# Layer 0's attention: scores two pairs ahead, a negated maximum, and a part of the stores on VectorE

**Profiler page.** The page is one execution under the profiler, slowest core; times in us unless marked ns, Lnnn a source line. Parts: engine busy times, 40 slices in busy tenths (PEclk is TensorE's granted clock), DMA queues, the critical chain, the costliest instruction groups (busy, mean ns, idle before and its releaser), DMA issues.

```text
span 1061.7 us, 19180 instructions
## 1 busy us (share of the span) xinstructions
PE 971.9 (92%) x6613; PEld 785.8 (74%) x6613; DVE 760.4 (72%) x1715; ACT 713.5 (67%) x1546; POOL 374.6 (35%) x509
## 2 busy tenths in 40 slices
PE   4689786468999999999999999999999999999977
PEld 2557564256888888888888888888888888888754
DVE  4887775765777777777767777777777777767775
ACT  3486777356777776776776777767767777777642
POOL 7951310353323344533223446232252632333000
PEclk9698989588999999999999999999999999999998
DMA  5000000412121121221211121222112211121000
GB/s 139 1 2 2 1 1 2 145 42 51 42 73 42 44 56 42 74 57 42 81 44 42 42 75 47 53 73 57 42 43 61 65 42 42 43 53 46 16 1 20
DMA packets 32900, 49.03 MB, mean 46 GB/s; under 512 B 5920, under 2 KB 26656, under 8 KB 32800
## 3 DMA queue, kind: packets, MB, share of 16 engines
q1 hardware_dynamic: 32800, 47.77, 17.0%
HBM read 12.49 MB, written 0.52 MB: 12 GB/s over the span
## 4 chain that ended last, share of the span: by engine, by line
PE 73%; DVE 3%; ACT 1%; issue 1%; DVEq 0%; ACTq 0%
PE PS L977 19%; PE PS L960 11%; PE PS L989 9%; PE PS L997 9%; PE PS L990 9%; PE PS L962 4%; PE PS L1006 3%; PE PS L902 2%; PE PS L904 2%; PE PS L903 2%; PE PS L939 1%; DVE negpart L1761 1%; PE PS L1062 1%; ACT PU L1290 1%; DVE PL L1773 0%
## 5 line engine op out<-in xcount | busy, mean ns | idle before, releaser
L1773 DVE TENSOR_TENSOR PL<-PS,PH 123x512 fp32r<-123x512 f32 (+1 forms) x416 | 283.9, 690 | 187.8 <-ACT PH L1300 185.2
L1300 ACT ACTIVATE PH<-PS 123x512 fp32r<-123x512 f32 (+1 forms) x416 | 246.1, 600 | 212.5 <-PE PS L977 212.5
L977 PEld LDWEIGHTS PS<-ident,PU 128*123 128x123 f32 (+1 forms) x1664 | 236.7, 185 | 53.1 <-issue 23.6
L977 PE MATMUL PS<-ident,PU 128*123 128x128 f32 (+1 forms) x1664 | 260.6, 279 | 2.1 <-ACT PU L1290 1.0
L1761 DVE TENSOR_REDUCE negpart<-PS 128x1 f32<-128x804 f32 x256 | 242.0, 986 | 6.9 <-PE PS L962 5.5
L1290 ACT ACTIVATE PU<-PS,negmax 128x804 f32<-128x804 f32 (+1 forms) x256 | 235.1, 928 | 11.1 <-DVE negmax L1764 11.0
L997 PE MATMUL PS<-PL,CNH 123*128 123x512 f32 (+1 forms) x416 | 192.3, 462 | 0.0
L960 PE MATMUL PS<-KN,QN 64*128 64x402 f32 x768 | 176.1, 362 | 1.1 <-issue 0.6
L568 POOL CAST KN<-K 128x402 fp32r<-128x402 f32 x128 | 67.2, 525 | 308.3 <-ACT K L1233 308.2
L962 PE MATMUL PS<-KX,QX 64*128 64x402 f32 x768 | 175.4, 361 | 0.0
L989 PE MATMUL PS<-PH,CNH 123*128 123x512 f32 (+1 forms) x416 | 169.9, 408 | 0.3 <-ACT OS L1306 0.3
(11 more groups left out here) (174 smaller groups left out, 1222.8 us busy)
## 6 DMA issues: line engine op xcount, KB each, us to landing
KX<-KN SPq DMA_DIRECT2D x128, 201.0 KB, 3.1
QX<-QN SPq DMA_DIRECT2D x64, 128.0 KB, 2.4
RAW<-in_ctxN SPq DMA_DIRECT2D x4, 832.0 KB, 4.6
RAW<-in_ctxT SPq DMA_DIRECT2D x4, 804.0 KB, 4.6
AT<-in_keys SPq DMA_DIRECT2D x2, 256.0 KB, 3.9
X<-in_x SPq DMA_DIRECT2D x1, 512.0 KB, 5.3
W<-in_w SPq DMA_DIRECT2D x2, 256.0 KB, 3.9
wkraw<-in_wk SPq DMA_DIRECT2D x1, 512.0 KB, 3.9
```

Source lines behind the costliest of these rows:

```text
L977: last = pe.transpose(PS[0:m, 4 + n % 2, u * P:(u + 1) * P], PU[:, i % 2, u, kt * TK:kt * TK + m], ident[:, :])
L1300: a.activation(PH[0:m, n % 2, :], PS[0:m, 4 + n % 2, :], ACT.Copy).then_inc(s_ph, 1)
L1773: v.tensor_tensor(PL[0:m, n % 2, :], PS[0:m, 4 + n % 2, :], PH[0:m, n % 2, :].bitcast(F32), ALU.subtract).then_inc(s_pl, 1)
```

**Old kernel.**

| | before |
|---|---|
| median of 3 runs | 1062.07 us (1059.28 to 1064.49) |
| profiled execution, its own time | 1063.48 us |
| span of its profile | 1061.7 us |
| mean granted TensorE clock | 0.955 |
| TensorE busy | 971.9 us (92%) |
| VectorE busy | 760.4 us (72%) |
| ScalarE busy | 713.5 us (67%) |
| GpSimd busy | 374.6 us (35%) |

**Reference program.**

```python
q = (x_q @ W_q.T).reshape(b, nq, H, HD)             # H = 16 heads of HD = 8
c_kv = x_kv @ W_kv_down.T
c_sel = c_kv[jnp.arange(b)[:, None, None], indices]  # 64 picks for each row
kv = (c_sel @ W_kv_up.T).reshape(b, nq, K, 2, H, HD)
k = kv[:, :, :, 0]
v = kv[:, :, :, 1]
scores = jnp.einsum('bqhd,bqkhd->bqkh', q, k) * SCALE
attn = jax.nn.softmax(scores, axis=2)
out = jnp.einsum('bqkh,bqkhd->bqhd', attn, v).reshape(b, nq, d)
return out @ W_out.T
```

**Change tried.** It does four things, all in layer 0's attention. TensorE issues the scores of pair n+2, no longer those of n+1, ahead of the turns of pair n. VectorE scales the scores by -SCALE0 and takes a minimum, which gives the negated maximum directly, and the separate negation is gone; the exponential takes its input with `scale=-1.0`. Pairs 2 and 6 of each tile are stored by VectorE, the other six by ScalarE. The logarithm of the next tile's counts is issued one pair earlier.

```diff
+        s_ptv = sem("l0_probsT_stored_vector")
...
+        def wait_stored(engine, n):
+            if n % 4 == 2:
+                engine.wait_ge(s_ptv, n // 4 + 1)
+            else:
+                engine.wait_ge(s_pts, n + 1 - (n + 2) // 4)
...
 def turn0(t, hp):
                 if n >= 2:
-                    pe.wait_ge(s_pts, n - 1)
+                    wait_stored(pe, n - 2)
...
 def out0(t, i):
-                pe.wait_ge(s_pts, 8 * t + 2 * i + 2)
+                wait_stored(pe, 8 * t + 2 * i)
+                wait_stored(pe, 8 * t + 2 * i + 1)
...
                     if t == hp == 0:
                         scores0(0, 0)
-                    if hp < 7:
-                        scores0(t, hp + 1)
+                        scores0(0, 1)
+                    if hp < 6:
+                        scores0(t, hp + 2)
                     elif t + 1 < NT:
-                        scores0(t + 1, 0)
+                        scores0(t + 1, hp - 6)
...
 def exps0(t, hp):
-                a.wait_ge(s_nb, n + 1)
+                a.wait_ge(s_t0, n + 1)
...
                     last = a.activation(P0[:, hp % 2, r, :], T0[:, hp % 2, r, :], ACT.Exp,
-                                        bias=nb0[:, h:h + 1], accum_out=sum0[:, u, h:h + 1])
+                                        scale=-1.0, bias=nb0[:, h:h + 1], accum_out=sum0[:, u, h:h + 1])
...
-                    if hp == 6 and t + 1 < NT:
+                    if hp == 5 and t + 1 < NT:
                         log_counts(t + 1)
...
-                    store0(t, hp)
+                    if hp % 4 != 2:
+                        store0(t, hp)
...
 def max0(t, hp):
-                                                  mask[:, t % 2, :], SCALE0, -3e38, ALU.add, ALU.max,
-                                                  mx0[:, 2 * hp + r:2 * hp + r + 1])
+                                                  mask[:, t % 2, :], -SCALE0, 3e38, ALU.add, ALU.min,
+                                                  nb0[:, 2 * hp + r:2 * hp + r + 1])
                 last.then_inc(s_t0, 1)
-                v.wait_ge(s_t0, n + 1)
-                v.tensor_scalar(nb0[:, 2 * hp:2 * hp + 2], mx0[:, 2 * hp:2 * hp + 2], -1.0, None,
-                                ALU.mult).then_inc(s_nb, 1)
+
+            def store0(t, hp):
+                n = 8 * t + hp
+                v.wait_ge(s_pt, n + 1)
+                if n >= 4:
+                    v.wait_ge(s_o0, n // 2 - 1)
+                v.tensor_copy(P0T[:, hp % 4, :, :, :].rearrange("p r k n -> p (r k n)"),
+                              PS[:, 2 + hp % 2, :]).then_inc(s_ptv, 1)
...
                     max0(t, hp)
...
+                    if hp % 4 == 0 and t + hp:
+                        store0(t + (hp - 2) // 8, (hp - 2) % 8)
...
+            store0(NT - 1, 6)
             spread_recip(NT - 1)
```

More of the change, by code:

```diff
@@ L248, in program @@
         s_qm = sem("masked_q_ready")
-        s_s0, s_t0, s_nb, s_p0, s_pt, s_pts, s_o0, s_rec, s_spr, s_rt, s_rts, s_on0, s_y0 = (
-            sem(n) for n in ("l0_scores", "l0_max", "l0_negmax", "l0_probs", "l0_probsT",
+        s_s0, s_t0, s_p0, s_pt, s_pts, s_o0, s_rec, s_spr, s_rt, s_rts, s_on0, s_y0 = (
+            sem(n) for n in ("l0_scores", "l0_max", "l0_probs", "l0_probsT",
                              "l0_probsT_stored", "l0_out", "l0_recip", "l0_recip_spread",
                              "l0_recip_turned", "l0_recip_stored", "l0_normed", "l0_proj"))
+        s_ptv = sem("l0_probsT_stored_vector")
         s_vz = sem("values_cleared")
@@ L1579, in tile_start @@
                 masked_q(v, t, 0).then_inc(g_qm, 1)
-                v.tensor_scalar(gbest[:, 1, :], mx0[:, :], 0.0, -3e38, ALU.mult, ALU.add)
+                v.tensor_scalar(gbest[:, 1, :], nb0[:, :], 0.0, -3e38, ALU.mult, ALU.add)
                 v.memset(gsum[:, :], 0.0).then_inc(g_step, 1)
```

**Forecast.** The prediction saw layer 0's softmax as a loop of waits, with TensorE becoming the limit after the change. About two thirds of a possible 19 us, 12 us, would be saved: 1050 us, between 1041 and 1059 us.

**Effect.** The edit saved 0.73% of the run time.

The changed kernel took 1054.3 us (median of 6 runs, 1053.98 to 1055.51) against 1062.78 us before (6 runs): a ratio of 0.9927, 95% interval 0.9908 to 0.9947, or 8.5 us less. The profiled execution has a span of 1052.9 us.

What follows compares the result with a forecast made beforehand.

Steps and rivals of the forecast that it cites:

- That the earlier scores take VectorE's wait away: Layer 0's softmax: scores go out one pair earlier, so VectorE's 13.2 us wait for them should nearly vanish.
- That the earlier logarithm and the dropped negation help: Layer 0's softmax: most of VectorE's 8.2 us logarithm wait goes; the negation, 0.25 us per pair plus handover, leaves the chain.
- That VectorE gets lighter, since 8.1 us of stores replace 10.8 us of negations: VectorE in layer 0's softmax: stores of an estimated 0.74 us each add 8.1 us, negations of 10.8 us go.
- That ScalarE's relief helps and TensorE becomes the limit: Layer 0's softmax, 98.5 us stretch: ScalarE loses 6.4 us of stores and needs 67.5 us; TensorE needs 85.7 us and limits.
- The prediction's way to a slower kernel: VectorE's late stores, behind count packing, hold TensorE's turns and lower its clock: 0.1 us per pair, 1068 us; chance 0.07.
- The sum: Layer 0's softmax stage: about two thirds of 19 us saved, 12 us, reaching the kernel's end whole.
- bound of 19 us: Layer 0's softmax stage: the saving if TensorE's 12.8 us wait for probabilities went entirely, 12.8 x 64/43.

**Why the prediction came out right in its direction, and which step failed.**

The cause of the outcome: three parts of the change together save 19.3 us, and the fourth, the two stores in each tile moved to VectorE, gives 11.5 of them back. The change with all stores left on ScalarE took 1042.85 us, with them 1054.3, and before it was 1062.78 (1062.17 in the runs beside the first of these).

- **That the earlier scores take VectorE's wait away** held: 22.9 us fell to 1.8. Alone on the kernel before they saved 6.1 us. But VectorE's wait for the next tile's counts grew from 2.3 to 18.8 us. TensorE's count matmuls stand behind the earlier scores, which wait for the maximum of two pairs before; that explains only a part, since with the count matmuls ahead of the scores 14.4 us were left. In the full change the earlier scores were worth nothing measurable: with scores one pair ahead again it took 1054.49 us.
- **That the earlier logarithm and the dropped negation help** held. VectorE's wait for the logarithm fell from 10.2 to 3.3 us. With the stores on ScalarE, scores ahead and the earlier logarithm saved 11.8 us together, 5.7 more than the scores alone; taking the negation into VectorE's minimum gave 6.9 more.
- **That VectorE gets lighter, since 8.1 us of stores replace 10.8 us of negations**, is the step that failed. It counted operations and not what follows from their place. The 16 stores took 11.0 us in the stage where 64 negations had taken 15.0, so that count was right. But in four of seven tiles the store pushed two operations on the counts behind the start of a GpSimd operation: in one such tile they took 0.90 and 1.12 us, where with the stores on ScalarE they took 0.29 and 0.28. The earlier scores have a share in this, since they bring GpSimd's start forward: with the stores on VectorE but scores one pair ahead the two operations stayed at 0.28 to 0.37 us. VectorE's busy time rose from 107.8 to 109.2 us over the stage, though the stage got shorter, where it is 94.9 us with the stores on ScalarE.
- **That ScalarE's relief helps and TensorE becomes the limit** failed with it. With all stores ScalarE had 106.0 us of work in a stage row of 131.4; with a quarter of them moved it had 99.5 in 144.4: less work and a longer stage. It had idled 40.4 us for VectorE's maximum before, and TensorE's wait for ScalarE's probabilities fell from 25.5 to 6.8 us with the two stores moved and without, so TensorE gained nothing there from ScalarE's relief. VectorE held the others up, at 72% busy in the faster kernel. A VectorE product of constants that nobody reads, put in place of the stores, took the kernel from 1042.85 to 1055.84 us. So VectorE's time in these places is price enough. The prediction's way to a slower kernel was late stores that hold TensorE's turns; that lateness isn't needed for the loss. The price depends on the place: 64 negations put back on VectorE, 14.6 us in all, cost only 6.9.
- **The sum** was a bound of 19 us times two thirds, 12 us, with a likeliest time of 1050; measured were 8.5 us and 1054.3, inside the range of 1041 to 1059. The term that was mis-sized is the exchange of work between ScalarE and VectorE: booked as a relief on both sides, it cost 11.5 us. The time lies in the range partly by luck: a gain larger than forecast (19.3 us, not 12) and a loss that was not forecast (11.5 us) offset each other. That the bound of 19 us agrees with the 19.3 us without the stores says less than it seems: the bound counted TensorE's wait alone and took its work as unchanged, but in that kernel TensorE was also busy 5.6 us less (113.7 against 119.3), at a higher clock.

What stays open is how the 11.5 us divide between VectorE's own longer work and TensorE's clock. The mean granted clock of the stage is 0.85 with the stores on VectorE and 0.91 without them, and TensorE's same work takes 120.7 us in one and 113.7 in the other: of the 13.0 us by which the stage's row is longer, TensorE is busy in 7.0 and idle in 6.0. The kernel with the unused products, whose TensorE program is that of the faster kernel, fell to 0.87 as well, with 119.0 us of TensorE work; over the whole kernel the clock was 0.954 to 0.959 in its four runs and 0.964 to 0.967 in the four without the products. So the lower clock follows from VectorE's work here. How much of the loss is the clock's was not separated. Nor was the price of the wait of 18.8 us for the counts, which was 16.8 us in the faster kernel too: issuing the count matmuls ahead of the scores left 14.4 us of it, and the time was about 2 us less, with overlapping intervals. Nor is it shown why the same time on VectorE costs more in the stores' places than as negations.

**What to carry to other kernels.**

Before moving work from one engine to another, ask which of the two the others wait for; the busy share doesn't tell it. Here ScalarE idled for VectorE's maximum and VectorE for ScalarE's logarithm, and the engine with the sequential step in every pair was the wrong one to give 11.0 us to, though it was only 72% busy. A quick test is an operation of the same length that nobody waits for, put in the place where the moved work would go: here it told of a loss of 13.0 us where the real stores lost 11.5. And a change with several parts should be timed without each of its parts: the sum of 8.5 us hid a gain of 19.3 and a loss of 11.5.

**What the runs showed of the hardware.**

- VectorE's `tensor_scalar` of 128x256 in f32, SBUF to SBUF, took 0.29 us with GpSimd at rest and 0.90 or 1.12 us beside a GpSimd `tensor_tensor` of 1.04 us on SBUF; in the changed kernel the medians of the two operations were 0.83 and 1.12 us. VectorE paid where it started second. GpSimd's two operations took 2.08 us there, and 2.08 us with all stores on ScalarE too, where they started 0.11 us behind a VectorE operation of 0.28 us; that GpSimd pays when it comes second is not shown here. The Trainium skill, "SBUF — State Buffer", section "SBUF: two separate sides", says that VectorE in a two-port mode and GpSimd lock a shared pair of ports, that the one that starts first has it for its whole instruction, and that the other blocks. The trace agrees for the case in which GpSimd started first: VectorE's operation that started at 127.62 us ended at 128.74, just after GpSimd's end at 128.59.
- The same 128x512 f32 block from PSUM to SBUF took VectorE 0.686 us and ScalarE 0.589 us, so the moved store was also the longer one.
- A product with both inputs in SBUF, 128x512 in f32, took VectorE 0.687 us, as long as that copy out of PSUM.
